# First attention stage reordered bank by bank, its normalisation on ScalarE, its router logits at its end, and a selection product moved to GpSimd

## The edit

- In the first attention the sums of banks 1 and 2 wait for the query product of the chunk two before (`s1_mul`) alone; only bank 0 still waits for that chunk's attention output (`s1_o`). This holds for `states` and for `carry`, and bank 0's sums are an own stage (`states0`).
- From chunk 2 on ScalarE normalises the tokens (`apply1a`), with a shift that GpSimd forms (`shift0`), where VectorE did it in `apply1`.
- The router's logits leave their place in the chunk loop: those of sequences 0 to 3, 4 to 5, 6 and 7 are computed at four points at its end. The last chunk has its own normalisation before the router, on VectorE with one power on GpSimd.
- The subtraction of a column from the raw query weights on GpSimd, one instruction of 128x1024, becomes four of 128x256, two chunks apart.
- `keys_values(2)` and `(3)` move from behind the transposes of the routes to before and beside `multiplied(0)`.
- In the second attention, for sequences 2 to 7, ScalarE copies the spread selection out of PSUM and GpSimd multiplies it, where VectorE multiplied it straight from PSUM.
- The dummy matmuls at the start go from 16 to 9; dummies of 6, 8 and 12 are added before the last transposes of the first attention, before the transposes of the routes, and before the spread of the selection.

The diff, without the list of semaphore names:

```diff
 EXPERT_BANKS = (4, 5, 7, 4)
-KEYS_BANKS = (7, 5, 7, 6)
-AWAKE = 16
+KEYS_BANKS = (7, 5, 3, 5)
+AWAKE = 9
 GATE = (slice(0, C * (B - 2)), slice(C * (B - 2), NT))
...
             def fold_out(k, c, b):
-                if k != NT // 2:
-                    return
-                pool.wait_ge(s["ld_w2"], 16 * 5)
-                pool.tensor_copy(fold[:, 0:1], wdt[:, 0:1])
-                pool.tensor_copy(fold[:, 1:], wq_raw[:, :, 0]).then_inc(s["m_fold"], 1)
-                pool.wait_ge(s["m_fold"], 1)
-                pool.tensor_tensor(wdt[:], wdt[:], fold[:, 0:1].broadcast_to([128, D]), ALU.subtract)
-                pool.tensor_tensor(wq_raw, wq_raw, fold[:, 1:, None].broadcast_to([128, NP, D]), ALU.subtract).then_inc(s["m_fold"], 1)
+                if k == 6:
+                    pool.wait_ge(s["ld_w2"], 16 * 5)
+                    pool.tensor_copy(fold[:, 0:1], wdt[:, 0:1])
+                    pool.tensor_copy(fold[:, 1:], wq_raw[:, :, 0]).then_inc(s["m_fc"], 1)
+                    pool.wait_ge(s["m_fc"], 1)
+                    pool.tensor_tensor(wdt[:], wdt[:], fold[:, 0:1].broadcast_to([128, D]), ALU.subtract).then_inc(s["m_fold"], 1)
+                if k in (8, 10, 12, 14):
+                    p = slice(k - 8, k - 6)
+                    pool.wait_ge(s["m_fc"], 1)
+                    pool.tensor_tensor(wq_raw[:, p], wq_raw[:, p], fold[:, 1 + p.start:1 + p.stop, None].broadcast_to([128, 2, D]),
+                                       ALU.subtract).then_inc(s["m_fold"], 1)
+
+            def shift0(part):
+
+                T = PARTS[part]
+                pool.tensor_scalar(shift[:, T], mv[:, T, 0], -1.0, None, ALU.mult).then_inc(s["s1_ms"], 1)
+                pool.wait_ge(s["s1_ms"], part)
+                pool.wait_ge(s["s1_rs"], part + 1)
+                pool.tensor_tensor(shift[:, T], shift[:, T], rstd[:, T], ALU.mult).then_inc(s["s1_sn"], 1)
             def last_root(k, c, b):
                 if k == 1:
                     root("s1", len(PARTS), PARTS[-1])
+                    shift0(len(PARTS) - 1)
             for part, T in enumerate(PARTS[:-1]):
                 root("s1", 1 + part, T)
+            shift0(1)
             def root1(k, c, b):
-                if c == 0:
-                    return
-                T = slice(k - 1, k + 1)
+                if k == NT - 1:
+                    pool.wait_ge(s["s1_va15"], 1)
+                    pool.tensor_tensor(rstd[:, k:], veps[:, k:], neghalf[:, k:], ALU.pow).then_inc(s["s1_rs15"], 1)
+                if k == NT - 1 or c == 0 and k < NT - 2:
+                    return
+                T = slice(k - c, k + 1)
                 pool.wait_ge(s["s1_mv"], k + 1)
...
                 last.then_inc(s["a_msk"], 1)
+            def choose(i):
+
+                work, b = next_slot(i)
+                if work == "spread" and b >= 2:
+                    pool.wait_ge(s["s3_ms"], b - 1)
+                    pool.wait_ge(s["s3_g"], b + 1)
+                    pool.tensor_tensor(hm[:, b % 2], hm[:, b % 2], hs[:, b], ALU.mult).then_inc(s["s3_hm"], 1)
+
             def root3(i):
                 if i % NP == 0 and 0 < i <= NK:
                     root("a3", i // NP)
                 if i % NP == 2 and i // NP < B - 1:
                     root("s3", i // NP + 2, slice(C, 2 * C))
-            a_steps(pool, (causal_zeros, root3))
+            a_steps(pool, (causal_zeros, choose, root3))
             def add_experts(b):
...
                     keys_values(1)
+            def apply1a(k, c, b):
+
+                if k < 2:
+                    return
+                for part, T in enumerate(PARTS):
+                    if k == T.start:
+                        act.wait_ge(s["s1_sn"], part)
+                act.wait_ge(s["s1_xT"], k - 1)
+                act.activation(xn[:, c, :], X[:, k, :], ACT.Identity, bias=shift[:, k:k + 1], scale=rstd[:, k:k + 1]).then_inc(s["s1_xna"], 1)
+
             def apply1b(k, c, b):
-                if c == 0:
+                if k == NT - 1 or c == 0 and k < NT - 2:
                     return
                 act.wait_ge(s["s1_sh"], b + 1)
                 if b >= 1:
                     act.wait_ge(s["s1_x1T"], b)
-                for j in range(C):
+                for j in range(c + 1):
                     n = C * b + j
...
                 act.copy(x1T[:, b, :].rearrange("p (c t) -> p c t", c=C), PS[:, 1:3, 3 * D:4 * D]).then_inc(s["s1_x1s"], 1)
-            chunks(act, ((8, apply1b), (1, turned_tokens), (5, turned_output), (9, turned1), (1, exponentials), (2, cut_high), (5, first_keys)))
+            chunks(act, ((1, turned_tokens), (5, turned_output), (9, turned1), (0, apply1a), (1, exponentials), (8, apply1b), (2, cut_high),
+                         (7, first_keys)))
             def gelu(b):
...
             act.activation(gb_[:], ga[:], ACT.Exp).then_inc(s["s2_e"], 1)
+            keys_values(2)
+            keys_values(3)
             made_high(0)
             made_high(1)
             gelu(0)
             gelu(1)
-            keys_values(2)
-            keys_values(3)
             for i in range(2, 8):
...
                 work, b = next_slot(i)
+                if work == "spread" and b >= 2:
+                    act.wait_ge(s["s3_m"], b + 1)
+                    act.wait_ge(s["s3_o"], b - 1)
+                    act.copy(hm[:, b % 2], PS[:, 7, :].rearrange("p (n t) -> p n t", n=2)).then_inc(s["s3_ms"], 1)
                 if work == "turn":
...
             def apply1(k, c, b):
-                for part, T in enumerate(PARTS):
-                    if k == T.start:
-                        v.wait_ge(s["s1_rs"], 1 + part)
-                if from_(k, 2):
-                    v.wait_ge(s["s1_xT"], k - 1)
-                v.tensor_scalar(xn[:, c, :], X[:, k, :], mv[:, k, 0:1], rstd3[:, k, :],
-                                ALU.subtract, ALU.mult).then_inc(s["s1_xn"], 1)
+                if k == 0:
+                    v.wait_ge(s["s1_rs"], 1)
+                if k < 2:
+                    v.tensor_scalar(xn[:, c, :], X[:, k, :], mv[:, k, 0:1], rstd3[:, k, :],
+                                    ALU.subtract, ALU.mult).then_inc(s["s1_xn"], 1)
                 if k in (1, 3):
...
                 v.bn_aggr(mv[:, k, :], stats[:, k, :]).then_inc(s["s1_mv"], 1)
+            def last_tokens(k, c, b):
+
+                if k == NT - 1:
+                    v.wait_ge(s["s1_mv"], NT)
+                    v.tensor_scalar(veps[:, k:], mv[:, k:, 1], LN_EPS, None, ALU.add).then_inc(s["s1_va15"], 1)
+                    v.wait_ge(s["s1_rs15"], 1)
+                    v.wait_ge(s["s1_x1T"], B - 1)
+                    v.tensor_scalar(x1n[:, c, :], X[:, k, :], mv[:, k, 0:1], rstd3[:, k, :], ALU.subtract, ALU.mult).then_inc(s["s1_x15"], 1)
+
             chunks(v, ((4, times_queries), (4, sums), (6, statistics1), (0, apply1), (4, guard), (6, aggregate1), (2, features), (4, attention),
-                       (5, residual1)))
+                       (5, residual1), (6, last_tokens)))
             link, _ = chain(v, "s2_vec")
...
                 v.wait_ge(s["s3_g"], b + 1)
-                if b >= 2:
-                    v.wait_ge(s["s3_o"], b - 1)
                 v.wait_ge(s["s3_m"], b + 1)
...
                 work, b = next_slot(i)
-                if work == "spread":
+                if work == "spread" and b < 2:
                     choose(b, 7)
...
             def turn_tokens(k, c, b):
-                pe.wait_ge(s["s1_xn"], k + 1)
+                pe.wait_ge(s["s1_xn"] if k < 2 else s["s1_xna"], k + 1 if k < 2 else k - 1)
                 if k >= 1:
...
                 pe.matmul(PS[:, 6, 2 * D:3 * D], oT[:, 128 * c:128 * c + 128], wo0[:], start=True, stop=True).then_inc(s["s1_pr"], 1)
+            def sums_of(k, c, b, g):
+
+                w, dst = slice(3 * D * g, 3 * D * g + 3 * D), PS[:, 3 * c + g, 0:3 * D]
+                if c == 0:
+                    return pe.matmul(dst, causal[:], kv[:, b % 2, w], start=True, stop=True)
+                return pe.matmul(dst, causal[:], kv[:, 2, w], start=False, stop=True, skip_group_check=True)
+
             def states(k, c, b):
                 pe.wait_ge(s["s1_kv"], k + 1)
                 if k == 0:
                     pe.wait_ge(s["ld_wa"], 16 * 3)
                 if k >= 2:
-                    pe.wait_ge(s["s1_o"], k - 1)
+                    pe.wait_ge(s["s1_mul"], k - 1)
                 if c == 0 and k >= 8:
                     pe.wait_ge(s["s1_x1s"], k // 2 - 3)
-                for g in range(3):
-                    w, dst = slice(3 * D * g, 3 * D * g + 3 * D), PS[:, 3 * c + g, 0:3 * D]
-                    if c == 0:
-                        last = pe.matmul(dst, causal[:], kv[:, b % 2, w], start=True, stop=True)
-                    else:
-                        last = pe.matmul(dst, causal[:], kv[:, 2, w], start=False, stop=True, skip_group_check=True)
-                last.then_inc(s["s1_pre"], 1)
+                sums_of(k, c, b, 1)
```

(74 more changed lines are left out.)

## What the kernel has to compute

```python
x = x + L0_attn(layernorm(x))      # the first attention
#   q, k = elu(.)+1 of the projections; v plain; 16 heads of 8
#   for each token: S += k v^T; z += k; out = (q S) / max(q.z, EPS)
#   out @ w_out.T
x = x + L0_ffn(layernorm(x))       # the experts
#   gate = softmax(x @ w_gate + b); top 2 of 8 experts per token
#   route = masked / masked.sum(over the 8 sequences) * 8
#   per expert and sequence: the 128 of the 256 tokens with the highest route
#   out[chosen] += gelu(x_chosen @ W1[e] + b1[e]) @ W2[e] + b2[e]
x = x + L1_attn(layernorm(x))      # 16 heads of 64, causal softmax
#   k, v = (x @ w_kv_down) @ w_kv_up; q = x @ w_q
x = x + L1_ffn(layernorm(x))       # shared SwiGLU and routed experts
```

## The kernel as it stood

| what | value |
|---|---|
| median of three runs | 559.44 us |
| the profiled execution | 559.34 us, span 557.6 us |
| PE busy | 519.6 us, 93% of the span |
| PE weight loads busy | 444.1 us, 80% |
| DVE busy | 402.4 us, 72% |
| ACT busy | 270.5 us, 49% |
| POOL busy | 183.3 us, 33% |
| mean granted TensorE clock | 0.978 |
| chain that ended last, by engine | PE 74%, DVE 16%, issue 4%, POOL 3%, ACT 2% |

### Profiler output for the unedited kernel

The page is one execution under the profiler, slowest core; times in us unless marked ns, Lnnn a source line. Parts: engine busy times, 40 slices in busy tenths (PEclk is TensorE's granted clock), DMA queues, the critical chain, the costliest instruction groups (busy, mean ns, idle before and its releaser), DMA issues.

```text
span 557.6 us, 9810 instructions
## 1 busy us (share of the span) xinstructions
PE 519.6 (93%) x3302; PEld 444.1 (80%) x3302; DVE 402.4 (72%) x1076; ACT 270.5 (49%) x670; POOL 183.3 (33%) x284
## 2 busy tenths in 40 slices
PE   7998997887899999999999999999999998999986
PEld 5554555766798998998988998998999887898774
DVE  4899788594476676676676776776877866789873
ACT  2333343582565565565565566556656653122120
POOL 3778664261121121111211221221121211466465
PEclk9999999697999999999999999999999999999998
DMA  6410000000000000000000000000000000000000
GB/s 178 166 25 23 20 21 1 0 2 0 1 0 1 2 1 1 1 2 0 2 1 2 1 1 1 2 1 1 2 2 0 2 1 2 0 21 11 9 20 19
DMA packets 6912, 7.62 MB, mean 14 GB/s; under 512 B 1872, under 2 KB 6032, under 8 KB 6864
## 3 DMA queue, kind: packets, MB, share of 16 engines
q1 hardware_dynamic: 6864, 7.01, 4.3%
HBM read 5.96 MB, written 1.05 MB: 13 GB/s over the span
## 4 chain that ended last, share of the span: by engine, by line
PE 74%; DVE 16%; issue 4%; POOL 3%; ACT 2%; POOLq 0%; DVEq 0%; ACTq 0%
PE PS L268 13%; PE PS L1311 13%; PE PS L269 12%; PE PS L270 12%; PE PS L1267 5%; PE PS L1269 3%; PE PS L1113 2%; PE PS L1103 2%; PE PS L1119 2%; POOL early L340 2%; PE PS L1223 1%; DVE rank L798 1%; PE PS L1280 1%; DVE top L797 1%; PE PS L1101 1%
## 5 line engine op out<-in xcount | busy, mean ns | idle before, releaser
L411 POOL TENSOR_SCALAR_AFFINE_SELECT pT<-pT 128x256 f32<-128x256 f32 x128 | 49.0, 407 | 224.2 <-ACT pT L555 224.2
L567 ACT CAST q_hi<-PS 1x128 fp32r<-1x128 f32 x256 | 66.1, 258 | 98.7 <-PE PS L1280 96.4
L1311 PE MATMUL PS<-U,pT 128*128 128x129 f32 x768 | 96.3, 275 | 0.3 <-DVE X L869 0.3
L1311 PEld LDWEIGHTS PS<-U,pT 128*128 128x128 f32 x768 | 91.6, 193 | 0.4 <-issue 0.4
L869 DVE SCALAR_TENSOR_TENSOR X<-PS,rden,X 128x128 f32<-128x128 f32 x256 | 78.1, 346 | 4.5
L852 DVE TENSOR_REDUCE negm<-PS 128x2 f32<-128x512 f32 x64 | 44.3, 692 | 38.7 <-PE PS L1269 38.6
L841 DVE TENSOR_TENSOR q_lo<-PS,q_hi 128x512 fp32r<-128x512 f32 x64 | 44.2, 691 | 37.8 <-ACT q_hi L546 37.4
L555 ACT ACTIVATE pT<-PS 128x768 f32<-128x768 f32 x64 | 51.9, 812 | 24.0 <-PE PS L270 23.7
L1267 PE MATMUL PS<-x_hi,q_hi 128*128 128x256 f32 (+1 forms) x256 | 47.8, 298 | 0.0
L268 PE MATMUL PS<-q_lo,x_hi 128*128 128x512 f32 (+1 forms) x128 | 44.1, 344 | 0.5 <-ACT q_hi L567 0.5
L270 PE MATMUL PS<-q_hi,x_hi 128*128 128x512 f32 (+1 forms) x128 | 43.2, 337 | 0.0
(11 more groups left out here) (205 smaller groups left out, 1219.4 us busy)
## 6 DMA issues: line engine op xcount, KB each, us to landing
U<-in_wraw SPq DMA_DIRECT2D x4, 512.0 KB, 5.8
wstage<-in_wcut SPq DMA_DIRECT2D x16, 104.0 KB, 2.0
out<-X SPq DMA_DIRECT2D x8, 128.0 KB, 2.3
X<-in_x SPq DMA_DIRECT2D x1, 640.0 KB, 6.0
X<-in_x SPq DMA_DIRECT2D x1, 256.0 KB, 3.5
expand<-in_c_expand SPq DMA_DIRECT2D x1, 256.0 KB, 3.8
wqkv<-in_wqkv SPq DMA_DIRECT2D x1, 192.0 KB, 2.4
X<-in_x SPq DMA_DIRECT2D x1, 128.0 KB, 2.4
```

The lines of the kernel that those rows point to most:

```text
L411: last = pool.affine_select(out=blk, in_=blk, compare_op=ALU.is_ge, fill=0.0, base=0, pattern=[[0, 2], [1, 128]], channel_multiplier=-1)
L567: last = act.copy(q_hi[0:1, k % RING, h, 128 * c:128 * c + 128], PS[row:row + 1, 1, 0:128])
L1311: last = pe.matmul(Y[:, h, c, :], pT[:, k % 2, o:o + 128], u129[:, p // 2 % RING, kt, 2 * (p % 2) + h, :], start=(kt == 0), stop=(kt == c))
```

## On the chip

Run time went down by 1.6%.

The changed kernel took 550.39 us (median of four runs, 549.73 to 551.91), the kernel before beside it 559.2 us. The ratio is 0.9836, with a 95% interval of 0.9812 to 0.9861: 8.8 us less. The profiled execution took 550.41 us, its span is 548.7 us where it was 557.6. Executions of one kernel fall into groups of a higher and a lower granted clock, up to 9.3 us apart, and a ratio leaves out an execution that took over 1.5% longer than the fastest of its kernel.

A forecast was written before the change was run, and what follows sets the result against it. TensorE and VectorE share the limit in the first attention, VectorE's chain alone in the router, TensorE nearly full in the second attention. Savings sum to 10.5 us, less 1.4 us for longer queues: 550.3 us, range 546 to 555.5.

The forecast's parts named there:

- Start: Start of the kernel: 9 dummies instead of 16 end near 4.9 us, up to 2.1 us earlier, of which 1.0 counted.
- The stall in the middle: First attention: GpSimd's subtraction in pieces ends the 1.87 us VectorE instruction and half-clock carry matmuls; 3.0 us less.
- The pairs of chunks: First attention: less normalising on VectorE and fewer logits on TensorE per pair; 2.0 us less of 5.2 us waits.
- From the last residual to the router's gate: Before the router: 5.69 us lie between; the last chunk's own chain should need about 4, so 1.7 us less.
- Around the selection: Router's selection: warmer matmuls and an earlier end of GpSimd's work give 1.3 us.
- The selection product: Second attention: TensorE's waits for it, 3.1 us in seven places, six moving to ScalarE; 1.5 us less.
- 1.4 us taken off for longer queues: Whole kernel: 1.4 us deducted from the 10.5 us sum for what longer ScalarE and GpSimd queues delay.

## Looking back

### Why the prediction was right, and which of its steps failed

The forecast was 550.3 us, and 550.39 us was measured. That the total fits so closely is partly luck: it is a sum in which too high and too low terms cancel. "Stretch" below is the time between two like events of the two profiled executions, whose spans are 557.6 and 548.7 us.

**The main cause.** Two savings make the outcome, and a third thing decides whether they are kept. First, the first attention reaches the query product of its last chunk, chunk 15, 5.0 us earlier. Of this, 3.7 us was won at one place, where a small VectorE instruction had taken 1.87 us beside a GpSimd subtraction of 2.00 us and six matmuls behind it had run at half the clock; with the subtraction in pieces alone, put into the kernel before, that place took 9.98 us instead of 13.36 us. Second, in the second attention TensorE no longer waits for VectorE's selection product: with that product back on VectorE the changed kernel's sequences took 41.0 us each again instead of 40.5 us, 3.1 us in all, and the kernel 553.1 to 555.0 us in its six executions that kept a mean clock of 0.985 or more. The rest adds up to under 1 us: 1.4 us lost between chunk 15 and the ranks, 1.3 us won around the selection and 1.0 us at the end.

What is won ahead of the router's stage is kept only where TensorE has its full clock there. The change made that stage depend on the clock. The stage runs from the last residual (the last attention output added to the tokens) over the gate (the first VectorE instruction on the router's logits) to the ranks (the VectorE chain that selects tokens). In the kernel before the granted clock was 0.50 from 100 to 108 us, and gate and ranks lay 7.16 us apart. In the changed kernel it was 7.18 us at a clock of 1.00, but 12.06 us at 0.50 (measured with the weight subtraction whole again); from the last residual to the gate it took 6.43 and 10.32 us. At half the clock the matmuls that now stand ahead of the routes' transposes are in the way: with the six dummy matmuls ahead of the last transposes taken out, eight matmuls that prepare the second layer's weights took 2.07 us and the eight further dummies 2.48 us there, the ranks came 12.02 us after the gate instead of 7.18 us, and the kernel took 554.14 us, against 550.3 and 550.8 us of the two executions of the changed kernel beside it that kept a mean clock of 0.987 (the other two took 555.1 and 558.6 us). The kernel before with the weight subtraction in pieces and 20 dummies around the selection, the rest as before, took 558.46 us against 557.97 us: it too was 3.3 us ahead at chunk 15 and lost all of it again, 2.1 us of it to eight dummies at half the clock ahead of the routes' transposes.

- **Start, 1.0 us less: missed.** Nine dummies instead of 16 end at 5.34 us, not at 4.9 us as was reckoned, and let TensorE start on the tokens 1.8 us earlier, but the first query product came 0.28 us later. The first running sums took 4.21 us instead of 2.20 us, at a granted clock of 0.79 over the first 15 us, where it was 1.00. In another execution with nine dummies that kept the clock at 1.00, the first query product came at 14.76 us, 0.44 us earlier than before. It was the exception: the other six profiled executions with nine dummies had 0.77 to 0.86, the three with 16 had 0.94 to 1.00.
- **The stall in the middle, 3.0 us less: right, 3.7 us.** From chunk 7 to chunk 9 it took 9.63 us instead of 13.36 us. With the subtraction whole again in the changed kernel the stall was back, a VectorE instruction of 1.70 us under a GpSimd one of 1.90 us that had started 0.23 us before it, but it cost only 0.8 us there, since no half clock followed. So most of the 3.7 us was probably the dip behind the stall, not the stall; the two loops differ in more than that. The Trainium skill (SBUF — State Buffer, "SBUF: two separate sides") states that GpSimd and VectorE, where VectorE works in a mode of two ports or with two SBUF inputs, share a pair of SBUF ports under an exclusive lock, which the one that starts first holds for its whole instruction. The two durations agree with it; no run here shows in which mode the VectorE instruction worked.
- **The pairs of chunks, 2.0 us less: right in kind, 1.6 us** (1.24 and 0.34 us in two stretches; the 0.34 us did not come again in a second profiled execution of the changed kernel, the 1.24 us did). The wait for VectorE's features went from 5.2 us to 0.3 us, but the waits for GpSimd's products grew from 3.7 us to 6.8 us. GpSimd is the engine that TensorE now waits for, yet it idles 1.8 us itself in a pair of 9.6 us, 0.59 us for VectorE and 1.21 us for ScalarE; which of them sets the pace was not tested. The bank-wise waits, put back together alone, were worth at most 0.6 us.
- **From the last residual to the router's gate, 1.7 us less: wrong in sign.** It took 6.43 us instead of 5.69 us. The step that failed was to count the last chunk's own chain and not what TensorE's program places in front of its transposes. The last tokens' scale was ready at 93.40 us, but their normalisation began at 94.32 us, behind TensorE's transposes of the sequence before; the tokens were ready at 95.0 us, the transposes began at 96.62 us, behind six dummies. Without these dummies it took 5.26 us, still more than the 4 us that were reckoned. The last residual itself came 5.82 us instead of 5.18 us after the last query product. Together the ranks begin 1.4 us later after chunk 15 than before. The same dummies make it likelier that the clock holds, so this loss pays for the larger gain.
- **Around the selection, 1.3 us less: the net was right, 1.3 us, by luck.** Both reasons given are in the trace: GpSimd's work ended earlier, so VectorE's selection in fp32 took 0.28 us instead of 1.34 us, and the first four matmuls behind it took 0.71 us instead of 1.22 us. They brought 2.85 us in the stretch to the first projection, twice what was forecast. The step that failed was to end the count there: the next stretch, to the first exponential, grew by 1.57 us, while the dip moved from 126 us to 134 us. Without the 8 and 12 dummies the changed kernel's five fastest executions took 550.0 to 550.8 us: they brought nothing.
- **The selection product, 1.5 us less: mis-sized, 3.0 us.** The waits fell by 2.0 us and the stretch by 3.0 us. The third microsecond stands in no single wait row, and its cause is not shown.
- **The end: not forecast, 1.0 us less.** From the last softmax exponential to the end it took 91.72 us instead of 92.72 us. Before, the stretch from 543 to 547 us had a granted clock of 0.57. The kernel before with the weight subtraction in pieces alone has the same program there; it kept 1.00 from 543 to 547 us and took 91.70 us, and with dummies added as well it had 0.57 again and took 92.89 us. So the clock, and not the changed order of the work, gave this microsecond.
- **1.4 us taken off for longer queues** had no row under it; it happens to stand where the losses at the start and at the router were.

The range of 546 to 555.5 us held the first timing. It was too narrow for the kernel's own spread: timed again, the changed kernel took 550.32, 550.83, 555.10 and 558.59 us. The same program keeps its clock in one execution and loses it in the next: the mean granted clocks of these four were 0.987, 0.987, 0.978 and 0.970, and with the subtraction whole again six executions took 552.3 to 554.0 us and four 557.8 to 558.5 us. The Trainium skill (TensorE: Matmul & The Clock Gate, "What's actually happening") states that the activity window by which TensorE's clock is set is free-running and does not reset when a kernel starts. That would let one program meet it differently each time, which agrees with these runs, but no run here shows the window itself.

### What to carry to other kernels

When a stage in which TensorE is thinly busy follows a dense one, find the granted clock of that stage in several executions before any saving ahead of it is counted: a saving of 3.3 us upstream was lost whole behind it. Before matmuls are moved ahead of one that another engine's chain waits for, price them at half the clock: from the gate to the ranks the kernel before took 7.16 us at 0.50, the changed kernel 7.18 us at 1.00 and 12.06 us at 0.50. Dummy matmuls pay only where they change whether the clock falls; without six at one place the kernel took 3.6 us more than where they held it (554.14 against the mean of 550.3 and 550.8 us), twenty at others brought nothing, and where the clock falls all the same they stand at half speed ahead of the work that counts. A term for a new chain needs the whole program order of the engine that serves it, not the chain's own durations alone.

### What the runs showed of the hardware that was not expected

- The clock of one stretch differs between executions and small variants with the same work in it. From 85 to 92 us TensorE was busy 6.12 us in the changed kernel and 6.13 us with the subtraction whole; from 96 to 100 us the granted clock was 1.00 in the one and 0.50 in the other. What made the difference is not shown.
- A dip moves. The kernel before with the weight subtraction in pieces had a granted clock of 0.61 from 126 to 130 us and 1.00 from 134 to 138 us; with 20 dummies added it had 1.00 and 0.63. The changed kernel, with the same 20 dummies, had 1.00 and 0.63 too, but 0.66 and 1.00 once its six other dummies were taken out.
- A small VectorE instruction with one SBUF input can be held for the length of a GpSimd one, and where this happens moves with the schedule: 1.87 us at the denominators before, 1.34 us at the fp32 selection before, 1.25 and 1.27 us at the bf16 selection in the kernel before with pieces and in the same with dummies, and 0.28 us for each of the two selection instructions in the changed kernel. Each long one began after the GpSimd instruction beside it and ended 0.03 to 0.25 us after that one.
